# The last 64 input channels of a qkv product on 64-row tiles, two channel tiles at a time

## The edit

The weights of the last 64 channels are no longer padded: both halves of the partitions hold the same 64 rows, and a product with them uses one half of the rows. Channel tiles are taken in pairs; in a pair the first uses rows 0 to 63 and the second rows 64 to 127. For that each place of the pixels has to be on both halves, so two DMAs make `xsw`, a copy of `xhi` with its halves exchanged. TensorE's convolutions stand before the pairs (2, 3), (4, 5) and (6, 7), and ScalarE's sorting of v moves with them.

```diff
-        w_hi = sb("w_hi", [128, 2, 3 * C])
+        w_hi = sb("w_hi", [128, 3 * C])
+        zeros = sb("zeros", [64, 128])
...
+        xsw = [arena[:, o0 + 512 * i:o0 + 512 * (i + 1)] for i in range(2)]
+        o0 += 1024
...
@@ SyncE, in step n of a half
+                        if 1 <= n <= STEPS:
+                            g = STEPS * hp + n - 1
+                            k = 4 if n > 1 else 2
+                            sp.wait_ge(S["xt_ready"], 3 * (g + 1))
+                            for z in range(2):
+                                sp.dma_start(xsw[g % 2][64 - 64 * z:128 - 64 * z, 0:128 * k],
+                                             xhi[g % 2][64 * z:64 * z + 64, 0:128 * k]).then_inc(S["swapped"], 16)
...
@@ ScalarE
-                            if n > 1 and 2 <= t < 5:
-                                sort_v(n - 1, t - 2)
+                            if n > 1 and t in (3, 5, 7):
+                                sort_v(n - 1, (t - 3) // 2)
...
@@ TensorE
-                        for t in range(9):
-
-                            if n > 1 and 1 <= t < 4:
-                                convolve(n - 1, t + 5)
-                            i = 9 * g + t
-                            if i >= 3:
-
-                                pe.wait_ge(S["pre_ready"], i - 2)
-                            for s in range(2):
-                                dst = bank[3 + i % 3][64 * s:64 * s + 64, 0:128 * k]
-                                mm(dst, w_lo[:, 64 * t:64 * t + 64], xlo[g % 2][:, s, 0:128 * k], start=True, stop=False)
-                                last = mm(dst, w_hi[:, s, 64 * t:64 * t + 64], xhi[g % 2][:, 0:128 * k], start=False, stop=True)
-                            last.then_inc(S["qkv_done"], 1)
+                        for ts in ((0, 1), (2, 3), (4, 5), (6, 7), (8,)):
+
+                            if n > 1 and 2 <= ts[0] < 8:
+                                convolve(n - 1, ts[0] // 2 + 5)
+                            dst = {}
+                            for t in ts:
+                                i = 9 * g + t
+                                if i >= 3:
+
+                                    pe.wait_ge(S["pre_ready"], i - 2)
+                                dst[t] = bank[3 + i % 3][:, 0:128 * k]
+                                for s in range(2):
+                                    mm(dst[t][64 * s:64 * s + 64, :], w_lo[:, 64 * t:64 * t + 64], xlo[g % 2][:, s, 0:128 * k], start=True, stop=False)
+                            if ts[0] == 0:
+                                pe.wait_ge(S["swapped"], 32 * (g + 1))
+
+                            for j in range(2):
+                                for z, t in enumerate(ts):
+                                    r = slice(64 * z, 64 * z + 64)
+                                    s = (z + j) % 2
+                                    from_ = xhi if s == z else xsw
+                                    last = mm(dst[t][64 * s:64 * s + 64, :], w_hi[r, 64 * t:64 * t + 64], from_[g % 2][r, 0:128 * k], start=False, stop=True)
+                                    if j:
+                                        last.then_inc(S["qkv_done"], 1)
```

More of the change, by code:

```diff
@@ L304, in motif_kernel @@
                  "rows_ready quarter_chain quarter_ready mv_ready mean_ready dev_ready var_ready veps_ready "
-                 "std_ready wide_ready col_ready gn_ready xa_loaded transposed xt_ready qkv_done pre_ready "
+                 "std_ready wide_ready col_ready gn_ready xa_loaded transposed xt_ready swapped qkv_done pre_ready "
                  "halo_done own_halo conv_done squared v_stored norm_done nrm_ready root_ready lg_ready "
@@ L352, in _ @@
             sp.dma_start(w_lo[:, :], qkv_w[0:128, :]).then_inc(setup_dma, 16)
-            sp.dma_start(w_hi[0:64, 0, :], qkv_w[128:192, :]).then_inc(setup_dma, 16)
-            sp.dma_start(w_hi[64:128, 1, :], qkv_w[128:192, :]).then_inc(setup_dma, 16)
+            sp.dma_start(w_hi[0:64, :], qkv_w[128:192, :]).then_inc(setup_dma, 16)
+            sp.dma_start(w_hi[64:128, :], qkv_w[128:192, :]).then_inc(setup_dma, 16)
             sp.dma_start(dwt[0:64, :, :], dw_w).then_inc(setup_dma, 16)
@@ L572, in _ @@
         def _(pool):
[L574 to L577, removed]
+            pool.memset(zeros[:, :], 0.0)
             pool.memset(pw[:, :, :], 0.0)
@@ L750, in _ @@
                             if hp and n == STEPS - 1:
-                                last = nc.scalar.activation(pre[64:128, t, 5, 1:129], w_hi[64:128, 0, 0:128], ACT.Copy)
+                                last = nc.scalar.activation(pre[64:128, t, 5, 1:129], zeros[:, :], ACT.Copy)
                             last.then_inc(S["pre_ready"], 1)
```

## What the kernel has to compute

```python
# x: (8, 128, 128, 192) float32
def _L0_conv_ref(x, qkv_w, dw_w, proj_w, temperature):
    qkv = jnp.einsum('bhwc,cd->bhwd', x, qkv_w)            # 192 -> 576 channels
    qkv = lax.conv_general_dilated(qkv, dw_w, ..., padding='SAME',
                                   feature_group_count=3 * c)   # 3 x 3, depthwise
    q, k, v = jnp.split(qkv, 3, axis=-1)
    ...                                                    # attention over channels, 4 heads
    return jnp.einsum('bhwc,cd->bhwd', out, proj_w)
x = x + _L0_conv_ref(_gn(x), ...)
x = x + _L1_conv_ref(_gn(x))                               # motif layer
```

## Where the time went without the edit

| | before |
|---|---|
| median of 3 runs | 17947.04 us |
| the profiled execution's own time | 17945.4 us |
| its span in the trace | 17943.6 us |
| mean granted TensorE clock | 0.859 |
| TensorE matmul busy | 14678.2 us (82%) |
| VectorE busy | 10989.0 us (61%) |
| ScalarE busy | 5659.3 us (32%) |
| matmuls with w_lo (L1229) | 1344.8 us busy, x5184 |
| matmuls with w_hi (L1230) | 1324.3 us busy, x5184 |
| convolution on TensorE (L1208) | 3061.0 us busy, x6912 |
| chain that ended last, by engine | PE 58%, DMA 16%, DVE 14% |

### Profiler output for the unedited kernel

How to read it: one execution, slowest core, us unless ns; L and a number is a source line. 1 busy time by engine, 2 the same in 40 slices (tenths; PEclk the granted TensorE clock), 3 DMA queues, 4 the chain that set the end, 5 groups by cost and what they waited for, 6 DMA issues and landing times.

```text
span 17943.6 us, 190545 instructions
## 1 busy us (share of the span) xinstructions
PE 14678.2 (82%) x75288; PEld 9559.1 (53%) x75288; DVE 10989.0 (61%) x18019; ACT 5659.3 (32%) x8880; POOL 2746.0 (15%) x1749
## 2 busy tenths in 40 slices
PE   8877898778897788977889778897788977889778
PEld 3556445654456544565445654456544565445654
DVE  7544876448763487644866348663486634866348
ACT  3223332233332333323333223332233323333223
POOL 0011400114001140011300113001130011300113
PEclk9878998789987899878988789887898878988789
DMA  2255612556225562255621556215562155621656
GB/s 66 63 139 158 159 42 60 144 157 156 44 59 146 156 155 43 59 147 157 152 46 56 148 159 150 47 55 154 153 149 48 54 156 152 152 44 54 165 147 148
DMA packets 1196624, 2018.55 MB, mean 112 GB/s; under 512 B 43810, under 2 KB 1034402, under 8 KB 1195684
## 3 DMA queue, kind: packets, MB, share of 16 engines
q1 hardware_dynamic: 1115812, 1533.96, 32.6%
q0 software_dynamic: 79872, 471.93, 11.3%
HBM read 1502.39 MB, written 503.32 MB: 112 GB/s over the span
## 4 chain that ended last, share of the span: by engine, by line
PE 58%; DMA 16%; DVE 14%; issue 7%; SPq 2%; ACT 1%; POOL 1%; POOLq 0%; DVEq 0%; ACTq 0%
PE bank L1208 17%; DMA arena<-x_normed,idxr 11%; PE bank L1303 9%; PE bank L1229 6%; PE bank L1230 6%; PE bank L1261 5%; PE bank L1242 5%; DVE arena L1121 5%; DVE arena L1110 4%; DMA arena<-x_normed 2%; PE bank L1289 1%; SPq L483 1%; DVE arena L1135 1%; PE bank L1270 1%; PE bank L1272 1%
## 5 line engine op out<-in xcount | busy, mean ns | idle before, releaser
L1345 PE MATMUL bank<-arena,cst 128*128 128x380 f32 x9120 | 3354.9, 513 | 684.2 <-DVE arena L1121 683.6
L926 DVE SCALAR_TENSOR_TENSOR arena<-arena,dwt 128x512 f32<-128x512 f32 x5376 | 3593.9, 746 | 0.0
L1208 PE MATMUL bank<-arena,diag 128*128 128x512 f32 x6912 | 3061.0, 597 | 0.0
L1303 PE MATMUL bank<-arena 126*120 126x216 f32 x9728 | 1911.1, 358 | 1081.3 <-issue 656.6
L1345 PEld LDWEIGHTS bank<-arena,cst 128*128 128x128 f32 x9120 | 1775.1, 201 | 1864.5 <-DVE arena L1121 840.5
L822 ACT ACTIVATE arena<-arena 128x1520 f32<-128x1520 f32 (+2 forms) x1152 | 1670.7, 1452 | 3479.3 <-DVE arena L1110 3247.9
L1110 DVE SCALAR_TENSOR_TENSOR arena<-arena,small 128x1520 f32<-128x1520 f32 (+2 forms) x1152 | 2008.3, 1775 | 750.2 <-DMA arena<-x_normed,idxr 505.1
L1303 PEld LDWEIGHTS bank<-arena 126*120 126x120 f32 x9728 | 1833.4, 190 | 1132.3 <-issue 1089.8
L1208 PEld LDWEIGHTS bank<-arena,diag 128*128 128x128 f32 x6912 | 1279.5, 189 | 1775.5 <-issue 1775.5
L636 POOL DMA_INDIRECT arena<-x_normed,idxr x896 | 1578.2, 1761 | 2687.1 <-DVE arena L1110 2581.0
L1121 DVE SCALAR_TENSOR_TENSOR arena<-arena 128x1520 bf16<-128x1520 f32 (+2 forms) x1152 | 1932.4, 1712 | 14.5 <-ACT arena L822 12.1
(11 more groups left out here) (161 smaller groups left out, 12397.5 us busy)
## 6 DMA issues: line engine op xcount, KB each, us to landing
arena<-x_normed SPq DMA_DIRECT2D x384, 756.0 KB
arena<-in_x SPq DMA_DIRECT2D x36, 3072.0 KB, 16.5
v_pieces<-arena SPq DMA_DIRECT2D x128, 768.0 KB, 3.3
arena<-v_pieces SPq DMA_DIRECT2D x192, 512.0 KB, 20.2
arena<-in_x SPq DMA_DIRECT2D x128, 768.0 KB, 5.9
x_rows<-arena SPq DMA_DIRECT2D x128, 768.0 KB, 4.3
arena<-x_rows SPq DMA_DIRECT2D x32, 3072.0 KB, 18.0
x_normed<-arena SPq DMA_DIRECT2D x32, 3072.0 KB, 12.1
```

The lines of the kernel that those rows point to most:

```text
L926: ins = nc.vector.scalar_tensor_tensor(a, tap(t, j), dwt[:, t, j:j + 1], a, ALU.mult, ALU.add)
L1208: last = mm(bank[6 + q % 2][:, :], diag[:, t - 6, j, :], pre[:, t, j // 3:j // 3 + 4, j % 3:j % 3 + 128], start=(j == 0), stop=(j == 8))
L1303: mm(bank[g % 2][0:120, 0:216], st[0:HM, w:w + WB, :], f[0:HM, :, w:w + WB + 4], start=(w == 0), stop=(w == WM - WB))
L1345: last = mm(dst, wgt, rows(src)[:, a:z, kj:kj + WM], start=False, stop=(k == 8), skip_group_check=True)
```

## Expected

TensorE was taken to set the pace. 2.3 us over 8 steps plus 1 us give 19.4 us per half, 310 us over 16, taken as 270 us: 17,680 us, range 17,530 to 17,980 us.

## Measured

The kernel now needs 1.7% less time.

The changed kernel takes 17634.27 us (median of 4 runs, 17619.44 to 17639.88), the kernel before in the same comparison 17945.03 us (4 runs, 17927.43 to 17965.79). The ratio is 0.9825, with a 95% interval of 0.9808 to 0.9842; the medians lie 310.8 us apart. The mean granted clock is 0.857, after 0.859.

What follows compares the result with a forecast made beforehand.

Steps and rivals of the forecast that it cites:

- four w_hi products at once: In the w_hi products of a channel-tile pair: four array quarters work together, 1.72 to 0.86 us, 3.44 us per step.
- TensorE sets the pace: In the qkv and convolution stage: TensorE is busy all 41.84 us of a steady step, VectorE 37.08 us.
- The changes of shape: In each step: six more changes of tile shape at 0.15 us, 0.9 us set against the gain.
- both switches of a tile between two convolutions: A tile between two 128 x 128 convolutions takes 1.87 instead of 1.72 us, 0.15 us for its switches.
- the reserve in the steady step: In each step: 0.2 us left for bank and halo waits, for a net gain of 2.3 us.
- the short step: The short step of each half: half of the 3.44 us is won there, net gain 1 us.
- the forecast's sum of 310 us: Over the kernel: 2.3 us over 8 steps and 1 us for the short one, 19.4 us per half, 16 times.
- the 40 us held back for VectorE: At the start of a half: VectorE's 37.1 us, near the new 39.5 us step, eats some gain; 270 us taken.
- The copy is hidden: Exchanged copy hardly a cost: first step's pixels ready at 78.9 us, first w_lo product at 86.13 us; later copies have a whole step.

## Review

### Why the prediction was right, and where its steps missed

**The main cause: four w_hi products at once.** The forecast was that the 64-column halves of the array already worked side by side, and that pairs of 64-row tiles would use the two row halves at the same time as well. That is what happened, and it is the whole gain. In the changed kernel the eight w_hi instructions of two channel tiles take 1.01 us, from their first start to the start of what follows; before, they took 1.72 us (two times 0.86). With the same unpadded products, but both tiles of a pair on the same 64 rows, they took 1.86 us and the kernel 18105.12 us, 471 us more than the changed kernel's 17634.27 us. With the new order and the pairs kept but the weights padded again they took 1.81 us and the kernel 17974.07 us, no better than the 17945 us before. Neither a smaller contraction nor the order of work wins anything here. By the Trainium skill, TensorEngine Tiling (Array Packing), Available Configurations, a 64 x 64 configuration has four tiles, and by Key Properties they work independently; by that rule, the trace agrees.

**It reached the end because TensorE sets the pace.** In a steady step TensorE was busy 41.84 of 41.84 us and is busy 39.23 of 39.23 us, so what is taken from it shortens the step. From the start of the first half to the start of the last, 15 halves later, the time fell from 16209.3 to 15924.8 us, 19.0 us a half, and 16 times that is 303 of the 311 us.

**The changes of shape were sized right in the steady step.** A change of shape is, for example, the way from a 128 x 64 product to one of 64 x 64 or 128 x 128. Six more in a step at 0.15 us were forecast. The kernel with unpadded products on the same rows differs from the one with pairs and padded weights by little but these: its step is 42.61 us against 41.72 us, 0.89 us for six, and the kernels lie 131 us apart. The row halves themselves give 3.38 us in a step (42.61 less 39.23 us; 3.44 us were forecast), so about a quarter of it is paid back. By the same page of the Trainium skill, Key Properties, changing the tiling mode drains TensorE; the trace agrees that a change costs time, 0.15 us each. One reading was loose: the 0.15 us was put down to both switches of a tile between two convolutions, but its row (364.21 to 366.08 us) is of a tile behind another tile, with one change alone. The change out of a convolution is in the convolution's own 7.92 us, against 7.79 us where three follow each other (23.37 us for three). The forecast counted single changes at 0.15 us, and so the sum holds.

**Missed: the reserve in the steady step.** 0.2 us of waits for banks and halos (the rows that two steps share) were put in each step and there are none. TensorE is busy without a gap, and the new order even saves 0.12 us. The step gained 2.61 us, not 2.3.

**Missed: the short step.** It was to give 1 us a half, from half of the 3.44 us less the changes of shape. Measured from its first product to that of the next step, it went from 11.63 to 12.31 us in the first half, and it is 0.64 us longer as a mean of the 16 halves. The row halves do give 1.72 us here: a pair's w_hi part takes 0.59 us, and 1.02 us with both tiles on the same rows. Two terms eat it. The step has no convolutions, so the change adds nine changes of shape and not six, 1.2 us or more. (The next step has none either: it fell by 2.08 us, from 17.55 to 15.47 us, and its nine changes cost 1.2 us, 18.84 us with unpadded products on the same rows less 17.65 us with pairs and padded weights.) And TensorE waits for ScalarE 1.96 us, where it waited 0.85 us. Tiles in pairs leave only one of the three banks free. With 256 columns the products are half as long, while ScalarE still takes 0.67 us in this half to empty a bank (0.60 us in a long step), and it normalizes the next pixels for 2.12 us in between. Together that is 1.72 less 1.2 less 1.1 us, a loss of 0.6 us against the measured 0.68 us. (The granted clock of this step is 1.00 in the first half and 0.71 to 0.78 in the others, in both kernels.) This timeline of the changed kernel shows the waits in brackets:

```profile
88.32 0.65 PE L1240 MATMUL bank<-arena,w_lo 128*64 128x256 f32 x4 [0.24 <-ACT arena L756]
...
90.33 0.65 PE L1240 MATMUL bank<-arena,w_lo 128*64 128x256 f32 x4 [0.18 <-ACT arena L756]
...
90.99 2.12 ACT L686 ACTIVATE arena<-bank,small 128x512 f32<-128x512 f32 x3
...
93.00 1.34 ACT L756 ACTIVATE arena<-bank 64x128 f32<-64x128 f32 x4
...
93.70 0.65 PE L1240 MATMUL bank<-arena,w_lo 128*64 128x256 f32 x4 [1.54 <-ACT arena L756]
```

The kernel before had one wait in this step:

```profile
93.88 0.66 PE L1229 MATMUL bank<-arena,w_lo 128*64 128x256 f32 x4 [0.85 <-ACT arena L747]
```

The two misses pull opposite ways. In each half the eight long steps give 20.1 us (306.34 to 286.22 us in the first), and the short one costs 0.6 us, where gains of 18.4 and 1 us were forecast; another 0.5 us goes on the way to the first w_lo product. Sixteen times 19.0 us is 304 us. That the forecast's sum of 310 us stands so close to the measured 311 us is this balance, and in that part luck.

**Missed: the 40 us held back for VectorE.** The forecast took 270 and not 310 us, since VectorE's 37.1 us a step came near the new 39.5 us and might delay TensorE at the start of a half. It didn't: TensorE has no gap between the end of the short step and the end of the half. In stretches of 39 us, busy time of VectorE (the third number behind the length, after TensorE and its weight loads) in the kernel before,

```profile
138.00:177.00 39.00, 39.00 (x142) 16.47 (x142) 38.76 (x65) 15.11 (x43) 0.00 (x0) 1.00 0.11 41
...
216.00:255.00 39.00, 39.00 (x145) 16.20 (x144) 34.27 (x55) 16.20 (x45) 0.00 (x0) 1.00 0.12 41
```

and in the changed kernel:

```profile
138.00:177.00 39.00, 39.00 (x150) 14.77 (x150) 38.76 (x65) 15.77 (x45) 0.00 (x0) 1.00 0.14 48
...
216.00:255.00 39.00, 39.00 (x152) 14.85 (x150) 38.80 (x64) 15.76 (x45) 0.00 (x0) 1.00 0.14 48
...
333.00:372.00 39.00, 39.00 (x138) 13.71 (x137) 38.80 (x64) 14.25 (x44) 0.00 (x0) 1.00 0.05 21
```

TensorE does no convolution in the first two steps and runs ahead, so VectorE starts a half with a backlog. Before, it had caught up by 216 us and then idled for 4.7 of 39 us. Now it works from its first convolution of the half to its last without a wait, as the first and the last row of its convolutions show in VectorE's timeline of the changed kernel:

```profile
101.58 0.98 DVE L933 TENSOR_SCALAR arena<-arena,dwt 128x512 f32<-128x512 f32 x2 [6.91 <-ACT arena L756]
...
395.50 1.69 DVE L939 SCALAR_TENSOR_TENSOR arena<-arena,dwt 128x512 f32<-128x512 f32 x2
```

The backlog stays below what would stop TensorE: ScalarE may overwrite a tile only when VectorE has finished that tile of the step before, so VectorE can lag by most of a step, and the half ends with 23.4 us of convolutions on TensorE alone. VectorE's last convolution ends at 397.2 us and TensorE's at 407.6 us. So 10.4 us a half is about all that a still faster TensorE could win before VectorE is the last to finish; this is an estimate from these two times, and no run tested it.

**The copy is hidden, as forecast.** With the DMAs of the exchanged copy and the wait for it left out, the steady step stayed at 39.23 us and the kernel took 17647.22 us, 13 us more than with them, while the two groups of runs overlap. At the start of a half there is a small price: in the first, TensorE waits for pixels 4.99 and not 4.30 us, and as a mean of the 16 halves the first w_lo product comes 0.5 us later. That makes 7 us over the kernel, too little to be seen in its whole time.

### What to carry to other kernels

Before padding a short contraction with zeros, see whether the other half of the rows could do another product: an independent output in another bank, with a copy of the moving data on the other partitions, brought this part of a pair from 1.72 us down to 1.01 us, of which 0.15 us are the change of shape behind it. Each change of tile shape costs about 0.15 us, so lay the products of one shape together, and count the changes in every kind of step: where no convolution stood between the pairs, the gain was smaller. Both tiles in one bank were not tried. Read how far the parts of the array already overlap from start-to-start distances and not from the length of an instruction. And look for what an unsaturated engine is still working off: VectorE has 37 us of work in a step of 39 us and is busy throughout, and so it is probably the next limit.

### What the runs showed of the hardware that was not expected

In this trace, products on different column halves run together though they are not neighbours in the program. The kernel before issues, for each tile, w_lo and w_hi for place 0 and then w_lo and w_hi for place 1, and w_hi of place 0 adds to what its w_lo left. Started strictly in that order, a tile alone between two convolutions would take three times 0.86 us, 2.6 us, because only the middle two could overlap. It took 1.87 us, the change of shape behind it included, and this timeline of the kernel before shows both w_lo products (four instructions) started ahead of both w_hi products:

```profile
125.10 1.09 PE L1229 MATMUL bank<-arena,w_lo 128*64 128x512 f32 x4
126.01 1.03 PE L1230 MATMUL bank<-arena,w_hi 128*64 128x512 f32 x4
126.97 7.99 PE L1208 MATMUL bank<-arena,diag 128*128 128x512 f32 x18
```

The Trainium skill, TensorE: Matmul & The Clock Gate, says under Step-by-step that only weight loads are pulled ahead and "The MATMULs themselves stay in program order". For products on different column halves the trace differs from the order in which the kernel is written, and the measured 1.87 us decides here. No run was made to test this order by itself, so whether TensorE itself starts them so, or whether they were already put in this order on the way from the kernel to the chip, stays open.
